# A two-layer graph network on one Trainium2 core: who adds each adjacency block to its transpose

**Trace summary.** How to read it: one execution, slowest core, us unless ns; L and a number is a source line. 1 busy time by engine, 2 the same in 40 slices (tenths; PEclk the granted TensorE clock), 3 DMA queues, 4 the chain that set the end, 5 groups by cost and what they waited for, 6 DMA issues and landing times. The chain is left out here.

```text
span 1287.3 us, 16602 instructions
## 1 busy us (share of the span) xinstructions
PE 874.8 (68%) x3888; PEld 371.5 (29%) x3888; DVE 1106.8 (86%) x2386; ACT 672.4 (52%) x1546; POOL 825.8 (64%) x454
## 2 busy tenths in 40 slices
PE   7792579465885578655795658856687468957554
PEld 3341234132331224212341323313243123413111
DVE  4624898998989899898989989898998999897994
ACT  5351357552674447553485536654376444855553
POOL 5959865678657766667656786577675877632002
PEclk9896799687995889877997879959898779969667
DMA  6857467755586556665567555866557746443550
GB/s 221 287 169 304 154 227 278 287 211 222 172 340 222 212 204 244 262 249 205 208 262 284 202 229 199 314 224 245 205 207 268 280 171 246 163 163 131 202 189 34
DMA packets 48647, 286.31 MB, mean 222 GB/s; under 512 B 5408, under 2 KB 7584, under 8 KB 21920
## 3 DMA queue, kind: packets, MB, share of 16 engines
q1 hardware_dynamic: 48560, 285.50, 60.1%
HBM read 281.28 MB, written 4.19 MB: 222 GB/s over the span
## 5 line engine op out<-in xcount | busy, mean ns | idle before, releaser
L707 ACT ACTIVATE exps<-adjt,low 128x512 f32<-128x512 f32 x512 | 337.8, 688 | 174.9 <-DVE adjt L505 174.7
L313 POOL TENSOR_TENSOR k_rows<-pair 128x1024 f32<-128x1024 f32 (+1 forms) x192 | 370.9, 1941 | 27.7 <-PE work L828 19.9
L924 PE MATMUL acc<-adjt,weighed 128*64 128x512 f32 x1024 | 302.2, 724 | 119.4 <-ACT weighed L718 119.2
L505 DVE SCALAR_TENSOR_TENSOR adjt<-adjt,dst,exps 128x512 f32<-128x512 f32 x512 | 361.6, 743 | 19.8 <-ACT exps L707 15.5
L495 DVE CUSTOM_DVE_ANT_0 adjt<-adjt,src_row 128x2048 f32<-128x2048 f32 x128 | 335.8, 2623 | 38.1 <-issue 23.0
L322 POOL TENSOR_TENSOR deg_inv<-deg,minus_half 128x1 f32<-128x1 f32 x128 | 189.7, 1483 | 169.1 <-DVE deg L470 169.0
L456 DVE CUSTOM_DVE_ANT_0 k_rows<-k_rows,gate 128x1024 f32<-128x1024 f32 (+1 forms) x192 | 260.5, 1380 | 29.6 <-POOL k_rows L313 24.8
L849 PE MATMUL acc<-k_rows,scaled 128*64 128x512 f32 (+3 forms) x640 | 184.2, 585 | 50.8 <-ACT scaled L633 50.8
L849 PE MATMUL acc<-left,scaled 128*64 128x512 f32 (+3 forms) x576 | 159.0, 540 | 39.6 <-ACT scaled L633 39.5
L623 ACT ACTIVATE left<-work 128x512 f32<-128x512 f32 (+3 forms) x288 | 147.6, 517 | 45.5 <-PE work L828 34.7
L828 PE MATMUL work<-cst,k_rows 128*128 128x128 f32 x960 | 147.4, 288 | 24.8 <-ACT left L623 11.1
(11 more groups left out here) (63 smaller groups left out, 815.9 us busy)
## 6 DMA issues: line engine op xcount, KB each, us to landing
adjt<-adj_t SPq DMA_DIRECT2D x128, 1024.0 KB, 5.1
pair<-adj_pairs SPq DMA_DIRECT2D x80, 1024.0 KB, 5.2
pair<-adj_pairs SPq DMA_DIRECT2D x16, 896.0 KB, 5.0
pair<-adj_pairs SPq DMA_DIRECT2D x16, 768.0 KB, 6.1
pair<-adj_pairs SPq DMA_DIRECT2D x16, 640.0 KB, 4.0
pair<-adj_pairs SPq DMA_DIRECT2D x16, 512.0 KB, 3.7
pair<-adj_pairs SPq DMA_DIRECT2D x16, 384.0 KB, 3.3
x_in<-x_rows SPq DMA_DIRECT2D x8, 512.0 KB, 6.5
```

The lines of the kernel that those rows point to most:

```text
L313: nc.gpsimd.tensor_tensor(k_rows[:, at:at + w], p[:, 0:w], p[:, w:2 * w], ALU.add).then_inc(s_sum, 1)
L505: nc.vector.scalar_tensor_tensor(a, a, dst[:, j:j + 1], exps[:, (q % 2) * CHUNK:(q % 2 + 1) * CHUNK], ALU.is_lt, ALU.mult, part_sum[:, 4 * ...
L707: nc.scalar.activation(exps[:, (q % 2) * CHUNK:(q % 2 + 1) * CHUNK], adjt[j % ADJT_SLOTS][:, q * CHUNK:(q + 1) * CHUNK], ACT.Exp, bias=low ...
L924: m = pe.matmul(chunk_of(acc1, q), weighed[j % 2][:, :], adjt[j % ADJT_SLOTS][:, q * CHUNK:(q + 1) * CHUNK], start=(j == 0), stop=False)
```

**Starting point.**

| | busy us | share of the span |
|---|---|---|
| VectorE (DVE) | 1106.8 | 86% |
| TensorE matmul (PE) | 874.8 | 68% |
| GpSimd (POOL) | 825.8 | 64% |
| ScalarE (ACT) | 672.4 | 52% |
| DMA queue of SyncE (q1), 285.50 MB | | 60.1% of 16 engines |
| GpSimd's sums of the pairs (L313), 192 of them | 370.9 | |
| VectorE's gate products (L456), 192 of them | 260.5 | |
| VectorE's logits (L495), 128 of them | 335.8 | |

**Reference program.**

```python
h = relu(layernorm(x))
Ws = 0.5 * (W + swapaxes(W, -1, -2))      # W = adj
A = sigmoid(U @ U.T)
K = Ws * A[None, :, :]
deg = maximum(K.sum(axis=-1), EPS)
d = rsqrt(deg)
K = K * d[:, :, None] * d[:, None, :]
x = x + w_scale * einsum('bnm,bmc->bnc', K, h)
# layer 1: h = relu(layernorm(x)) @ W1; logits 0.8*adj + 0.2*(src_i + dst_j), masked where <= 0,
# softmax over axis 1, times h, relu; x = x + that
```

**Modification.** The unit's first half is loaded by SyncE into a buffer of half the size, of which there are now six. When it has landed, GpSimd issues a DMA that reads the second half from HBM and adds it to the buffer. VectorE then reads the buffer and writes the product to `k_rows`. The waits that guard `k_rows` move from GpSimd to VectorE, and a buffer is reloaded when VectorE has taken the unit (`s_k`). Two rows of a graph (units 0 to 3) and the buffers of units 4 and 5 are done ahead; before, units 0 to 10 were summed ahead.

```diff
-PAIR_SLOTS = 3
+PAIR_SLOTS = 6
...
-SUM_IN = {r: UNITS_OF[r + 1] for r in range(UNIT - 1, TILES - 1)} | {2: [11, 12], 3: [13, 14], 4: [15]}
-SUMS_AHEAD_AT = {8: [0], 9: [1], 10: [2], 11: [3], 12: [4], 13: [5, 6], 14: [7], 15: [8]}
-SUMS_AHEAD_END = [9, 10]
+MADE_IN = {r: [n for k in K_IN[r] for n in UNITS_OF[k]] for r in range(TILES)}
+ADDS_AT = {1: [6, 7, 8, 9], 2: [10, 11, 12, 13], 3: [14, 15, 16, 17], 4: [18, 19, 20, 21], 5: [22], 6: [23]}
+ADDS_AHEAD = 4
+J_AHEAD = 9
...
-        pair = [sb(f"pair{i}", 2 * UNIT * P) for i in range(PAIR_SLOTS)]
+        pair = [sb(f"pair{i}", UNIT * P) for i in range(PAIR_SLOTS)]
...
             def load_pair(b, n):
-                sp.dma_start(pair[n % PAIR_SLOTS][:, 0:PAIR_AT[n + 1] - PAIR_AT[n]],
-                             pairs[b, :, PAIR_AT[n]:PAIR_AT[n + 1]]).then_inc(s_pair[n % PAIR_SLOTS], 16)
+                w = (PAIR_AT[n + 1] - PAIR_AT[n]) // 2
+                sp.dma_start(pair[n % PAIR_SLOTS][:, 0:w],
+                             pairs[b, :, PAIR_AT[n]:PAIR_AT[n] + w]).then_inc(s_pair[n % PAIR_SLOTS], 16)
...
-                        sp.wait_ge(s_sum, len(UNITS) * b + n + 1)
+                        sp.wait_ge(s_k, len(UNITS) * b + n + 1)
                         load_pair(b, n + PAIR_SLOTS)
...
-            def sum_unit(b, n):
...
-                nc.gpsimd.tensor_tensor(k_rows[:, at:at + w], p[:, 0:w], p[:, w:2 * w], ALU.add).then_inc(s_sum, 1)
+            def add_unit(b, n):
+                w = (PAIR_AT[n + 1] - PAIR_AT[n]) // 2
                 pool.wait_ge(s_pair[n % PAIR_SLOTS], 16 * (len(UNITS) // PAIR_SLOTS * b + n // PAIR_SLOTS + 1))
+                nc.gpsimd.dma_start(pair[n % PAIR_SLOTS][:, 0:w], pairs[b, :, PAIR_AT[n] + w:PAIR_AT[n + 1]],
+                                    accum_op=ALU.add).then_inc(s_added[n % PAIR_SLOTS], 16)
...
             def step(b, l0, more):
                 for j in range(1, TILES):
                     if l0:
+                        for n in ADDS_AT.get(j, []):
+                            add_unit(b + 1, n)
                         for r in ROWS_AT.get(j, []):
-                            row(b + 1, r, SUM_IN.get(r, []))
+                            row(b + 1, r)
...
             def k_unit(b, n):
-                dve.wait_ge(s_sum, len(UNITS) * b + n + 1)
+                ... (the waits on s_filled and s_mm0 that guarded k_rows on GpSimd)
+                dve.wait_ge(s_added[n % PAIR_SLOTS], 16 * (len(UNITS) // PAIR_SLOTS * b + n // PAIR_SLOTS + 1))
-                k = k_rows[:, K_AT[r] + at:K_AT[r] + at + w]
-                nc.vector.tensor_tensor_reduce(k, k,
+                nc.vector.tensor_tensor_reduce(k_rows[:, K_AT[r] + at:K_AT[r] + at + w], pair[n % PAIR_SLOTS][:, 0:w],
                                                gate[:, GATE_AT[r] + at:GATE_AT[r] + at + w],
                                                0.5, 0.0, ALU.mult, ALU.add,
                                                deg_part[:, col:col + 1]).then_inc(s_k, 1)
```

More of the change, by code:

```diff
@@ L79 @@
 K_IN = {r: [r] if r >= UNIT else [r + 1] if r + 1 < UNIT else [] for r in range(TILES)}
-SUM_IN = {r: UNITS_OF[r + 1] for r in range(UNIT - 1, TILES - 1)} | {2: [11, 12], 3: [13, 14], 4: [15]}
-SUMS_AHEAD_AT = {8: [0], 9: [1], 10: [2], 11: [3], 12: [4], 13: [5, 6], 14: [7], 15: [8]}
-SUMS_AHEAD_END = [9, 10]
-AHEAD = min(min(units) for units in SUM_IN.values())
+MADE_IN = {r: [n for k in K_IN[r] for n in UNITS_OF[k]] for r in range(TILES)}
+ADDS_AT = {1: [6, 7, 8, 9], 2: [10, 11, 12, 13], 3: [14, 15, 16, 17], 4: [18, 19, 20, 21], 5: [22], 6: [23]}
+ADDS_AHEAD = 4
+J_AHEAD = 9
 J_AGG, J_X1, J_CENTER, J_NORM, J_TURN, J_NEXT = 10, 11, 12, 13, 14, 14
@@ L154, in gnn_program @@
         s_drained = sem("work_drained")
-        s_sum = sem("pairs_summed")
+        s_added = [sem(f"pair_added{i}") for i in range(PAIR_SLOTS)]
         s_k = sem("k_units_made")
@@ L252, in step @@
                     if l0:
-                        load_pairs_behind(b + 1, [n for r in ROWS_AT.get(j, []) for n in SUM_IN.get(r, [])], not more)
+                        load_pairs_behind(b + 1, [n for r in ROWS_AT.get(j, []) for n in MADE_IN.get(r, [])], not more)
                     if j >= 2:
                         load_adjt_behind(b, j - 2, not l0)
-                    if more:
-                        load_pairs_behind(b + 2, SUMS_AHEAD_AT.get(j, []), False)
                     if j == J_CENTER and more:
@@ L261, in step @@
                 load_adjt_behind(b, TILES - 2, not l0)
-                if more:
-                    load_pairs_behind(b + 2, SUMS_AHEAD_END[:1], False)
                 if l0:
@@ L266, in step @@
                 if more:
-                    load_pairs_behind(b + 2, SUMS_AHEAD_END[1:], False)
-                sp.wait_ge(s_out, b + 1)
+                    load_pairs_behind(b + 2, UNITS_OF[0] + UNITS_OF[1], False)
+                sp.wait_ge(s_out, b + 2)
                 sp.dma_start(out[b, :, :], left[:, AGG_T:AGG_T + ROW]).then_inc(s_stored, 16)
@@ L278, in _ @@
             load_pairs_behind(0, range(len(UNITS)), False)
-            load_pairs_behind(1, UNITS_OF[0], False)
             for j in range(ADJT_SLOTS):
@@ L283, in _ @@
             load_x(1)
-            load_pairs_behind(1, range(len(UNITS_OF[0]), AHEAD), False)
+            load_pairs_behind(1, UNITS_OF[0] + UNITS_OF[1], False)
             with sp.Fori(0, BATCH - 2) as b:
@@ L293, in _ @@
         def _(pool):
-            def sum_unit(b, n):
[L296 to L309, removed]
-                pool.wait_ge(s_pair[n % PAIR_SLOTS], 16 * (len(UNITS) // PAIR_SLOTS * b + n // PAIR_SLOTS + 1))
-                at, w = K_AT[r] + (c0 - r) * P, (c1 - c0) * P
-                p = pair[n % PAIR_SLOTS]
-                nc.gpsimd.tensor_tensor(k_rows[:, at:at + w], p[:, 0:w], p[:, w:2 * w], ALU.add).then_inc(s_sum, 1)
-            def sum_row(b, r):
-                for n in UNITS_OF[r]:
-                    sum_unit(b, n)
+            def add_unit(b, n):
+                w = (PAIR_AT[n + 1] - PAIR_AT[n]) // 2
+                pool.wait_ge(s_pair[n % PAIR_SLOTS], 16 * (len(UNITS) // PAIR_SLOTS * b + n // PAIR_SLOTS + 1))
+                nc.gpsimd.dma_start(pair[n % PAIR_SLOTS][:, 0:w], pairs[b, :, PAIR_AT[n] + w:PAIR_AT[n + 1]],
+                                    accum_op=ALU.add).then_inc(s_added[n % PAIR_SLOTS], 16)
             def invert_degree(b, r):
@@ L323, in invert_degree, with row @@
                                         ALU.pow).then_inc(s_deg, 1)
-            def row(b, r, units):
+            def row(b, r):
                 if r >= 2:
                     invert_degree(b, r - 2)
-                for n in units:
-                    sum_unit(b, n)
             def add_layer0(b):
@@ L377, in move_x1 @@
             def move_x1(b):
[L379 to L382, removed]
+                pool.wait_ge(s_out, b + 1)
                 nc.gpsimd.tensor_tensor(x1[:, :], x1_next, one[:, 0:1].to_broadcast([P, ROW]),
@@ L399, in step @@
                             normalize(2 * (b + 1) + 1)
-                    if more:
-                        for n in SUMS_AHEAD_AT.get(j, []):
-                            sum_unit(b + 2, n)
+                    if more and j == J_AHEAD:
+                        for n in range(ADDS_AHEAD):
+                            add_unit(b + 2, n)
                 if more:
@@ L405, in step @@
                     center(2 * (b + 2), x_in[:, :])
-                if more:
-                    sum_unit(b + 2, SUMS_AHEAD_END[0])
                 lone(b)
                 if more:
-                    sum_unit(b + 2, SUMS_AHEAD_END[1])
+                    for n in range(ADDS_AHEAD, PAIR_SLOTS):
+                        add_unit(b + 2, n)
                     normalize(2 * (b + 2))
@@ L417, in _ @@
             center(0, x_in[:, :])
-            sum_row(0, 0)
+            for n in range(PAIR_SLOTS):
+                add_unit(0, n)
             normalize(0)
[L420 to L425, removed]
+            for r in range(1, TILES + 2):
+                for n in MADE_IN.get(r + 1, []):
+                    add_unit(0, n)
+                row(0, r)
             pool.wait_ge(s_cst, 16)
-            sum_row(1, 0)
             add_layer0(0)
             center(1, x1_next)
-            sum_row(1, 1)
+            for n in range(ADDS_AHEAD):
+                add_unit(1, n)
             normalize(1)
-            sum_row(1, 2)
-            sum_row(1, 3)
             pool.wait_ge(s_filled, work_base(0) + W_XN + 2)
             center(2, x_in[:, :])
-            sum_row(1, 4)
             normalize(2)
-            sum_unit(1, AHEAD - 1)
+            for n in range(ADDS_AHEAD, PAIR_SLOTS):
+                add_unit(1, n)
             with pool.Fori(0, BATCH - 2) as b:
@@ L449, in k_unit @@
                 r, c0, c1 = UNITS[n]
-                dve.wait_ge(s_sum, len(UNITS) * b + n + 1)
+                first = n == UNITS_OF[r][0]
+                again = not (isinstance(b, int) and b == 0)
```

(14 more changed lines are left out.)

**Predicted.** DMA was to replace VectorE as the bound of steps 1 to 8, giving back their gain plus 2 us a graph; 5 us a graph remained outside. Seven graphs: 35 less 14, about 21 us faster, 1265 us, range 1185 to 1375.

**Outcome.** The edit cost 7.5% of the run time.

The changed kernel takes 1387.62 us (median of four runs, 1374.07 to 1391.2), the kernel before 1289.18 us on the same chip: a ratio of 1.0746 (95% interval 1.0693 to 1.0799). The prediction was 1265 us, range 1185 to 1375.

The account below looks back on a forecast made before the run.

Parts of the forecast that it names:

- Removing GpSimd's sums frees VectorE: VectorE's gate products and logits: without GpSimd's sums slowing them, 14 us for a graph, about 105 us in all.
- An adding transfer costs twice its bytes: Second halves added by DMA in steps 1 to 8: two inputs to read, so 6.0 MB priced at twice its bytes.
- The stage becomes bound by DMA and takes 74 us, 2 more than before: Steps 1 to 8: 27.6 MB of DMA work takes 74 us against 72.3, so the stage's gain is given back.
- the work was spread over eight steps: Steps 1 to 8: all 27.6 MB, or 74 us, of DMA work counted against the stage as one.
- the engines run full: Steps 1 to 8: the 16 DMA engines move about 373 GB/s if full, which gives 74 us.
- Most of the 105 us would come: Case of an add priced as a plain load: the stage needs 58 us of DMA and most of the gain comes.
- Transfers in a closed turn: Rival: load, add, product, reload holds the six buffers; stage 90 us, about 1376 us in all; slower given 0.40.
- What stays kept outside the stage: Outside steps 1 to 8 of a graph: some 5 us of the gain remain for each graph.

**Why the prediction was wrong.**

**The outcome's main cause.** The kernel became slower because each unit (up to eight 128x128 blocks of a graph's matrix) now gets its second half by an adding DMA, which holds the DMA engines twice as long as a copy (5.49 us for a MB against 2.74) and lands later (8.2 us from issue against 5.6). With the add left out and every byte still moved, the kernel took 1271.85 us, 18 us under the kernel before; with the add it took 1387.62. So the add's price is 116 us, and it alone turns the small gain into the loss. The second cause is order: GpSimd, ScalarE and VectorE work in order, and what others need stands in GpSimd's program behind its waits for loads. With the add kept, but GpSimd taking its inverse degrees before it waits for the step's loads, the kernel took 1341.09 us: that order costs 46 us. With both edits it took 1251.10 us. As they interact (the order is worth 21 us without the add), no single split between the two is right; that the add is the larger is shown in both orders (116 and 90 us).

**Removing GpSimd's sums frees VectorE: right.** The prediction said 14 us a graph, about 105 in all. With the second halves neither loaded nor added the kernel took 1192.33 us, 98 us under 1290.10 for the kernel before; it also moved a quarter less data. VectorE's busy time fell by 122 us there and by 128 us in the changed kernel. The mean gate product of 128x1024, 2.22 us before between 270 and 970 us, took 1.44 us there after the change. The Trainium skill states the mechanism, page "SBUF — State Buffer", section "SBUF: two separate sides": a VectorE instruction with two inputs in SBUF contends with a GpSimd instruction that reads SBUF. The trace agrees, with 1.22 us for a product where GpSimd is quiet against 2.97 beside a sum.

**An adding transfer costs twice its bytes: right.** It was an estimate that no row priced. Measured: 5.49 us of the 16 engines for a MB, against 2.80 for the plain queue in the same trace and 2.74 for the same transfers without the add. The Trainium skill, page "Collectives: The Full Stack", Part 3, gives the reason for a reduction's half rate between cores as two source reads for each chunk. The factor of 1.96 to 2.00 here is of that size; no run here shows its reason.

**"The stage becomes bound by DMA and takes 74 us, 2 more than before": the step that failed.** A graph takes 16 steps, and its new sums are made in steps 1 to 8, the stage. The prediction took the DMA work of the stage, 74 us, for its time. The work itself was nearly right: 80 us of engine time, mean of five graphs. But the stage took 92.4 us, where it had taken 75.0 before. Two things were wrong in that step.

First, the work was spread over eight steps. The adds are all issued in steps 1 to 6, four a step in steps 1 to 4. Steps 1 to 5 of one graph held 60 us of DMA work (35 for adds, 25 for plain transfers), more than the 50.8 us that the stretch had taken before; steps 6 to 8 hardly changed (24.2 and 25.0 us). A share averaged over a stage hid a crowd in its first half. No run spread the adds or put more of them ahead, so what the crowd alone costs is open.

Second, it was held that the engines run full. Steps 1 to 5 took 65.4 us for those 60. And without the add the stage's DMA work was 61 us, as the prediction had it for that case (58), and VectorE's work 63 us, yet the stage took 78.0 us. "Most of the 105 us would come" at the price of a plain load was therefore wrong too: 18 us came, and 39 with the inverse degrees first. The second halves as transfers of their own cost 80 and 59 us even without the add, in a chain of load, issue, transfer, product and reload. How that splits between the chain and the engines' work is open.

**Transfers in a closed turn: named as the rival, and near the outcome.** The prediction had "the chain load, add, product, reload holds the six buffers as long" as its way to the slower side, with 90 us for the stage and 1376 us in all, and gave slower 0.40. It did not work out the chain's time; it gave it the price of an add at three times its bytes, which was not what was measured. So the closeness of 90 to 92.4 us is in part luck, and the range ended at 1375, below the rival's own time. The chain of waits shows such a turn, with one link that the prediction missed: GpSimd waits for the load before it takes the inverse degrees, ScalarE stands behind these for 286 us in all, and its exponentials come late for VectorE (150 us). Total capacity alone does not explain the time. With the layer 1 loads cut to a quarter, the DMA share of steps 1 to 5 fell from 0.92 to 0.84, but their length stayed near 66 us and the kernel still took 1359.54 us. With the inverse degrees first the share is 0.99, and there the engines are close to the bound.

**What stays kept outside the stage: right in size.** The prediction kept 5 us a graph; steps 9 to 15 fell from 57.1 to 51.9 us. Not foreseen was the first graph: its logits begin at 132.7 us, hardly before the 135.4 of the kernel before, and at 120.7 us without the add.

**Room for descriptors: a smaller part.** GpSimd stood for 91 us before adding transfers with no releaser named. With four times the room (and the gates of rows 8 to 15 not kept) that idle fell to 3.5 us. The kernel took 1375.62 us in the change's order (not clear of 1387.62), and 1320.43 in place of 1341.09 with the inverse degrees first.

Open: how the 90 to 116 us of the add divide between engine time and later landing (8.2 us from issue for 512 KB, against 5.6 for a copy), since the runs change both at once. Nor did any run use more than six buffers.

**What to carry to other kernels.**

Before work moves to an adding DMA, count its bytes twice and set them against the DMA time of the few steps in which they are issued, not of the whole stage: a share of 0.59 over the stage hid that its first five steps would be asked for 60 us of engine time in 51. A sum of DMA work is only a lower bound for the stage: with plain copies the engines had 61 us of work and VectorE 63, and the stage took 78. Then follow the in-order programs: an engine that waits for a transfer holds back everything behind it in its program, so short work that others wait for goes ahead of such a wait (46 us here). A transfer in place of a compute instruction also lengthens the time for which its buffer is held; where a reload closes the loop, follow one turn of it in the chain of waits and compare it with the step that it has to fit (15.1 us here, for a step of 11.9 before).

**What the runs showed of the hardware.**

- An adding DMA from HBM into SBUF, 128 rows of up to 4 KB: 5.49 us of all 16 engines for a MB (copy: 2.74), 144 packets a transfer (27648 for 192) against 99 (18944 for 192), 962 ns of GpSimd to issue against 560.
- With 1 KB a partition of descriptor room GpSimd stood, in the stretches looked at, after three adding transfers. It stood for up to 6.1 us at a time and 91 us in all, and the profile names no releaser for it; with 4 KB 3.5 us were left.
- With the sums gone from GpSimd, VectorE's logits took under 2.35 us in 108 of 128 cases, against 86 before. One at 640.60 us took 3.97 us; GpSimd was adding two 128x1024 tiles in SBUF when it began. So the contention is not gone where GpSimd still computes.
